# Writing eight experts' gelu with the expert index innermost

### What does this kernel compute?

```python
def _L0_ffn_ref(x, gate_w, gate_b, expert_w, expert_b):
    pooled = x.mean(axis=1)
    logits = pooled @ gate_w.T + gate_b
    topk_vals, _ = jax.lax.top_k(logits, K)
    min_topk = topk_vals[:, -1:]
    masked = jnp.where(logits < min_topk, -jnp.inf, logits)
    gates = jax.nn.softmax(masked, axis=-1)
    expert_out = jax.nn.gelu(jnp.einsum('bsd,eod->beso', x, expert_w) + expert_b[None, :, None, :], approximate=False)
    return jnp.einsum('be,beso->bso', gates, expert_out)
...
x = x + _L0_xattn_ref(_layernorm(x, axis=-1), ctx_1024, ctx_1024, mask_Bx1xSxS2_bf0, ...)
x = x + _L0_ffn_ref(_layernorm(x, axis=-1), L0_ffn_gate_w, L0_ffn_gate_b, L0_ffn_expert_w, L0_ffn_expert_b)
x = x + _L1_xattn_ref(_layernorm(x, axis=-1), ctx_1024, ctx_1024, fside_Bx1xSxS2_0, ...)
x = x + _L1_ffn_ref(_layernorm(x, axis=-1), L1_ffn_W1, L1_ffn_b1, L1_ffn_W2, L1_ffn_b2, ...)
```

### Which lines change?

The eight gelu outputs of a channel are stored beside each other. Before, `work` held expert by expert: element `e * 128 + d`. After, it holds `d * 8 + e`. ScalarE still reads PSUM in its order of columns and now writes with a step of eight float32 (32 bytes) between one element and the next. GpSimd's multiply goes through the buffer from its start to its end in both versions; the gates, repeated 128 times each before, are now a row of eight repeated 128 times. VectorE's reduction read each group of eight with a step of 128 float32 (512 bytes), and now reads eight neighbours. The number of instructions, the amount of data and the order of steps are the same.

```diff
@@ weigh_experts, GpSimd
-                    buf = work_of("experts", t).rearrange("p h k -> p (h k)").rearrange("p (e d) -> p e d", e=E)
-                    nc.gpsimd.tensor_tensor(buf, buf, gates[:, t].unsqueeze(2).broadcast_to([P, E, D]),
+                    buf = work_of("experts", t).rearrange("p h k -> p (h k)").rearrange("p (d e) -> p d e", e=E)
+                    nc.gpsimd.tensor_tensor(buf, buf, gates[:, t].unsqueeze(1).broadcast_to([P, D, E]),
                                             ALU.mult).then_inc(sem("experts_weighed"), 1)
@@ experts, ScalarE
                     wait_work_free(act, (step, n))
-                    drain(two(work_of(step, n[0]).rearrange("p h k -> p (h k)")), key, func=ACT.Gelu)
+                    dst = work_of(step, n[0]).rearrange("p h k -> p (h k)")
+                    drain(dst.rearrange("p (d j e) -> p j e d", j=2, e=E // 2), key,
+                          psum(key)[:].rearrange("p j (e d) -> p j e d", d=D), ACT.Gelu)
@@ add_experts, VectorE
                     V.tensor_reduce(expert_sum[:], work_of("experts", t).rearrange("p h k -> p (h k)")
-                                    .rearrange("p (e d) -> p d e", e=E), AX, ALU.add).then_inc(sem("experts_summed"), 1)
+                                    .rearrange("p (d e) -> p d e", e=E), AX, ALU.add).then_inc(sem("experts_summed"), 1)
```

### What does the profiler show before the change?

One profiled execution on the slowest core, in us unless ns is written; L12 is line 12 of the kernel. 1 busy time (PEld: TensorE's weight loads), 2 busy tenths in 40 slices (PEclk: granted clock), 3 DMA queues, 4 the chain that ended last, 5 costly groups with the idle time before them and its releaser, 6 DMA issues.

```text
span 311.4 us, 4112 instructions
## 1 busy us (share of the span) xinstructions
PE 255.0 (82%) x1462; PEld 150.6 (48%) x1462; DVE 199.7 (64%) x513; ACT 183.2 (59%) x205; POOL 106.1 (34%) x64
## 2 busy tenths in 40 slices
PE   0877989978209999996999899883948999969893
PEld 0644568634008766532743356221533536639483
DVE  4633766388783753689876979845518887942824
ACT  1369676435602885866487987389671465372360
POOL 1219999365200202260111654234402114540100
PEclk9999999797758996899999989978796999979999
DMA  8997000000000000000000000000000000000101
GB/s 198 285 272 152 0 2 0 0 2 0 1 0 1 2 0 2 0 0 0 1 0 2 0 0 3 0 0 1 3 0 0 2 0 2 0 0 2 35 2 34
DMA packets 13190, 7.83 MB, mean 25 GB/s; under 512 B 3033, under 2 KB 12530, under 8 KB 13042
## 3 DMA queue, kind: packets, MB, share of 16 engines
q1 hardware_dynamic: 13170, 7.57, 9.8%
HBM read 7.04 MB, written 0.52 MB: 24 GB/s over the span
## 4 chain that ended last, share of the span: by engine, by line
PE 53%; DVE 17%; ACT 14%; issue 6%; POOL 3%; SPq 3%; DMA 3%; DVEq 0%; ACTq 0%; POOLq 0%
ACT below L553 7%; PE big L1173 7%; PE big L1137 6%; PE big L1157 5%; PE small L1129 5%; PE big L1076 5%; PE big L988 5%; PE big L1215 4%; PE small L1093 4%; SPq L394 3%; PE big L1112 3%; DMA ranked_w<-in_L_ffn_W_dram 3%; DVE work L669 2%; PE small L1184 2%; DVE keys L778 2%
## 5 line engine op out<-in xcount | busy, mean ns | idle before, releaser
L553 ACT ACTIVATE below<-ranked_w,trial 128x2048 bf16<-128x2048 f32 (+1 forms) x31 | 62.0, 2001 | 27.7 <-DVE trial L723 25.7
L429 POOL TENSOR_TENSOR rstd<-var_eps,half_exp 128x4 f32<-128x4 f32 x14 | 14.8, 1058 | 93.2 <-DVE var_eps L630 93.2
L442 POOL TENSOR_TENSOR work<-work,row_max 128x1024 f32<-128x1024 f32 x16 | 30.9, 1934 | 34.1 <-DVE row_max L673 34.1
L1173 PE MATMUL big<-vo_w,ctx_T 128*64 128x512 f32 x128 | 32.7, 658 | 0.0
L436 POOL TENSOR_TENSOR wide<-keys,head_mask 128x2048 f32<-128x2048 f32 x8 | 29.1, 3660 | 10.1 <-ACT keys L461 8.7
L1137 PE MATMUL big<-ctx_T,qk_w 128*128 128x512 f32 x64 | 31.5, 625 | 0.0
L995 PEld LDWEIGHTS small<-signs,groups 128*128 128x128 f32 x62 | 11.4, 209 | 29.1 <-issue 25.7
L449 POOL TENSOR_TENSOR work<-work,gates 128x1024 f32<-128x1024 f32 x8 | 15.3, 1914 | 25.1 <-DVE gates L826 15.3
L461 ACT ACTIVATE wide<-big 128x1024 f32<-128x1024 f32 x16 | 16.0, 1020 | 13.1 <-PE big L1173 13.1
L995 PE MATMUL small<-signs,groups 128*128 128x1 f32 x62 | 10.6, 240 | 15.2 <-ACT below L553 15.1
L454 POOL TENSOR_TENSOR work<-work,row_inv 128x1024 f32<-128x1024 f32 x8 | 15.2, 1908 | 22.6 <-DVE row_inv L921 22.6
(11 more groups left out here) (190 smaller groups left out, 498.9 us busy)
## 6 DMA issues: line engine op xcount, KB each, us to landing
ranked_w<-in_L_ffn_W_dram SPq DMA_DIRECT2D x4, 256.0 KB, 7.1
ctx_tok<-in_ctx_dram SPq DMA_DIRECT2D x1, 512.0 KB, 4.2
xt<-in_x_dram SPq DMA_DIRECT2D x1, 512.0 KB, 5.1
raw<-in_L_xattn_Wo_dram SPq DMA_DIRECT2D x1, 512.0 KB, 4.1
raw<-in_L_xattn_Wq_dram SPq DMA_DIRECT2D x1, 512.0 KB, 5.3
raw<-in_L_xattn_Wk_dram SPq DMA_DIRECT2D x1, 512.0 KB, 6.8
w<-in_L_xattn_W_dram SPq DMA_DIRECT2D x2, 256.0 KB, 8.0
expert_w<-in_L_ffn_expert_w_dram SPq DMA_DIRECT2D x1, 512.0 KB, 8.9
```

Of the source, the lines that this page charges most:

```text
L442: nc.gpsimd.tensor_tensor(buf, buf, by_head(row_max[:, t]), ALU.subtract).then_inc(sem(f"shifted{step[-1]}"), 1)
L553: nc.scalar.activation(below[:], searched(r), ACT.Sign, bias=trial[:, r:r + 1], scale=-0.5 / bit_of(r), accum_out=signs[:, r:r + 1]).then_ ...
L1173: ins = nc.tensor.matmul(ps[KEYS * h2:KEYS * h2 + KEYS, j], ctx_T[:, at:at + KEYS], heads_j, start=True, stop=True)
```

### What were the times without the change?

| | us |
|---|---|
| time before, median of 2 (314.73 to 319.32) | 317.03 |
| the profiled execution's own time | 313.11 |
| its span | 311.4 |
| TensorE matmul busy | 255.0 (82%) |
| VectorE busy | 199.7 (64%) |
| ScalarE busy | 183.2 (59%) |
| GpSimd busy | 106.1 (34%) |

### Did it help?

Change in run time: +2.4%.

| | before | after |
|---|---|---|
| median, us | 317.26 (10 executions, 313.03 to 319.32) | 323.48 (11 executions, 320.81 to 325.97) |
| ratio, 95% interval | | 1.024 (1.018 to 1.030) |
| profiled execution, us | 313.11 | 326.24 |
| its span, us / mean granted clock | 311.4 / 0.917 | 324.5 / 0.884 |
| TensorE, VectorE, ScalarE, GpSimd busy, us | 255.0, 199.7, 183.2, 106.1 | 266.7, 192.0, 190.7, 110.1 |

The changed kernel is slower by 6.2 us (323.48 - 317.26), 2%. The two profiled executions lie 13 us apart, twice the difference of the medians, so their spans and busy times are not compared as a whole here, but stretch by stretch further down.

What follows compares the result with a forecast made beforehand. TensorE was taken to bound most of the kernel. Two shorter reductions on the path gave 2 x 0.72 = 1.4 us less, with gelu and multiply left as they were: 315.6 us, between 312.0 and 319.0 us.

Steps and rivals of the forecast that it cites:

- The reduction would take 1.2 us: VectorE's reduction in each of eight tiles: 1.2 us instead of 1.94, so 5.8 us less busy time.
- Two reductions of eight would count: The first half's second-tile reduction and the second half's last one lie on the path: 2 x 0.72 = 1.4 us.
- ScalarE's gelu would stay near 1.03 us: ScalarE's gelu in the expert tiles: the scattered write was expected to leave its 1.03 us nearly unchanged.
- The prediction's own slower case: ScalarE's write slows by 1.94/1.22, 0.6 us more in each of eight: 3.4 us more at worst, 320.4 us.
- GpSimd walks through its buffer as before: GpSimd's multiply in the expert tiles: left at 1.9 us because its walk through the buffer is unchanged.
- Lengthenings of the gelu other than two: In the slower case, two of eight 0.6 us lengthenings are on the path; the others delay search and PSUM release.

### Why was the prediction wrong?

The prediction was 315.6 us, between 312.0 and 319.0; it measured 323.5 us. The main cause of the measured outcome is that the new layout slowed the two engines ahead of the reduction: ScalarE's gelu from 1.03 to 2.04 us, and GpSimd's multiply from 1.90 to 2.35 us. With the gelu's lengthening taken away (same layout in SBUF, with the step in the read of PSUM) the kernel took 317.97 us beside 323.77 us of the changed one, on the same chip; with the multiply's taken away, 318.50 us. Much of that price came not as the engines' own time but through TensorE's clock. Point by point:

- The reduction would take 1.2 us instead of 1.94. Right: 1.21 us. Changed alone, it took the kernel from 317.5 to 314.6 us (ratio 0.995, interval 0.987 to 1.003, so the gain isn't beyond doubt).
- Two reductions of eight would count, one in each half, 1.4 us. Half right: with the reduction alone, the stretch of the first half's expert tiles took 25.7 us as before, so the one there did not count, and that of the second 24.1 instead of 25.0. Another 1.8 us came in a search step behind the second half, where TensorE ran at a granted clock of 1.00 instead of 0.71.
- ScalarE's gelu would stay near 1.03 us though it writes with a step, which no row had shown. Wrong, and the step that failed first: it took 2.04 us. The nearest row pointed the other way, as VectorE's reduction took 1.94 us reading with a step and a maximum over as many neighbours 1.22. Measured, ScalarE pays twice the time from a step of 16 bytes on. The prediction's own slower case had the right mechanism but took VectorE's factor, 1.94/1.22 = 1.6, where ScalarE's is 2.0, so 1.0 us a tile and not 0.6.
- GpSimd walks through its buffer as before, so it stays at 1.9 us. Wrong: 2.35 us. Its first operand is read as before, but the second, the gates, went from one value repeated 128 times to a row of eight.
- Lengthenings of the gelu other than two would be off the path, but for some delay of the search. Wrong for ScalarE in the second half: there it works almost without a gap, and each gelu's lengthening moves the next one (3.81 to 4.67 us from one to the next). At an equal granted clock (0.93 and 0.94) the stretch of the second half's expert tiles went from 25.0 to 28.4 us with the gelu changed alone; between the changed kernel and the one with the step in the read of PSUM, the gelu's part there is 2.5 us. In the first half it is right: 31.4 and 31.5 us in these two.
- The sum had no term for TensorE's clock. In the first half VectorE's norm ended later beside the longer multiplies, and TensorE waited for it 1.92 to 2.00 us in the five traces with a longer multiply, against 1.03 to 1.55 us in the five others; the twelve matmuls behind it took 6.95 to 7.00 us in four of the five, and 8.58 in one, instead of 5.55. Behind the second half TensorE waited 3.00 us for ScalarE in the changed kernel, against 2.62 with the step in the read of PSUM, and the same 16 matmuls took 6.57 us instead of 3.65; the step of the search around them took 7.0 us at a granted clock of 0.58 instead of 4.0 us at 1.00. Waits longer by 0.4 to 0.9 us thus stood ahead of matmuls slower by 1.4 to 3.0 us. By the Trainium skill ("TensorE: Matmul & The Clock Gate", HAM oscillation) a long enough gap between groups of matmuls drops the clock to half, and the next group starts slow. The traces agree that the clock falls behind waits; that the last wait alone decides it they do not show.

The upper bound of the prediction's slower case, 320.4 us, lies under the measured 323.5 as well. With ScalarE's true price its sum would have given 317.0 + 8.1 - 1.4 = 323.7 us, but by luck: it puts all eight lengthenings on the path, where the first half's are hidden, and it leaves out the multiply and the clock.

Two things stay open. The first is a stretch of the first half, from the 11th to the 14th decision of the search of 31 steps that runs beside the layers, in which the profiled executions fall in two groups: 25.7 to 26.7 us at a granted clock of 0.87, and 30.5 to 31.5 us at 0.72 or 0.73. The kernel before, the one with the reduction alone and the one with the gelu alone are in the first. All others are in the second, also the one with the multiply alone, where the clock was 0.62 already ahead of its first multiply (115.3 to 123.8 us of that trace), while the kernel before had 0.79 ahead of its own (115.9 to 122.5 us). So these 5 us, which are part of the 13 us between the two profiled spans, can't be laid to the change by the traces. With one trace of each kernel, and two of the changed one, it isn't known how often each falls in which group, and a part of the measured 6.2 us may be such a shift. The second is whether both lengthenings together cost more than their sum: the 1.9 us by which they do in the medians are within the scatter.

### What carries over to other kernels?

A layout can move its price from the reader to the writer, as here from VectorE's read (1.94 to 1.21 us) to ScalarE's write (1.03 to 2.04 us): before making one engine's inner step small, look at what step it leaves to the others, in bytes, for the write and for each operand. Where ScalarE reads from PSUM and writes to SBUF, put the step into the read; here that took 1.02 us against 2.04, with the same layout in SBUF. An engine's share over the span says little about whether its slack is there where the change acts, and a handoff that makes TensorE wait a little longer can cost several times that in clock: here 0.4 us more of waiting stood ahead of 16 matmuls that took 2.9 us longer.

### What did the runs show that had not been expected?

- ScalarE's write to SBUF with a step of 2 float32 took 1.09 us for 1,024 elements, with 4 it took 1.99; VectorE's read took 1.22 and 2.00. Larger steps, up to 128, took 1.95 to 2.03 us and 1.90 to 2.01. ScalarE's read of PSUM with steps of 2, 8 and 128 took 1.02 to 1.03 us.
- GpSimd's multiply of 1,024 elements took 1.90 us with a second operand that repeats a value over 128 elements, 1.97 when it repeats over eight, 2.35 with a row of eight repeated, and 1.89 with a row of four repeated.
- VectorE's norm beside GpSimd's multiplies grew by 0.46 and 0.41 us, though none of its own instructions was changed: the two lines ended 0.85 and 0.54 us behind the end of the multiply beside them, in the kernel with the multiply of before and in the changed one.
- TensorE's first twelve matmuls behind that norm took 5.55 us in all five traces where it had waited 1.03 to 1.55 us for it, and 6.95 us or more in all five where it had waited 1.92 to 2.00 us.
